# Keys and queries of the first half split by ScalarE casts and minus-identity matmuls, and the first maxima in another order

**Profile.** One profiled execution on the slowest core, in us unless ns is written; L12 is line 12 of the kernel. 1 busy time (PEld: TensorE's weight loads), 2 busy tenths in 40 slices (PEclk: granted clock), 3 DMA queues, 4 the chain that ended last, 5 costly groups with the idle time before them and its releaser, 6 DMA issues.

```text
span 299.3 us, 5526 instructions; the slowest of 8 cores (296.1 to 299.3 us)
## 1 busy us (share of the span) xinstructions
PE 244.5 (82%) x2173; PEld 153.1 (51%) x2173; DVE 187.2 (63%) x433; ACT 138.4 (46%) x238; POOL 73.1 (24%) x110
## 2 busy tenths in 40 slices
PE   3783765767988799959989989858999997999990
PEld 3632534654555233313433423346778885888880
DVE  3669979833579858835887899873347971031126
ACT  2321265376541666526989578655464111021121
POOL 8801091041000431101112122100362432053121
PEclk9995597599999879966999999995899999999998
DMA  6332006016252248435317349700000000000002
GB/s 167 81 82 69 4 11 38 0 53 165 95 95 90 105 125 133 135 116 151 132 41 260 125 108 302 224 3 2 1 4 0 0 2 3 2 0 2 0 0 70
DMA packets 13605, 22.43 MB, mean 75 GB/s; under 512 B 3463, under 2 KB 9767, under 8 KB 13575
## 3 DMA queue, kind: packets, MB, share of 16 engines
q10 hardware_dynamic: 4672, 11.78, 13.0%
q1 hardware_dynamic: 7815, 10.01, 12.7%
q0 software_dynamic: 1088, 0.22, 1.6%
HBM read 18.94 MB, written 3.13 MB: 74 GB/s over the span
## 4 chain that ended last, share of the span: by engine, by line
PE 67%; DVE 11%; ACT 9%; issue 8%; DMA 2%; POOL 1%; ACTq 0%; DVEq 0%; POOLq 0%
PE psum L1656 20%; PE psum L1272 7%; PE psum L1289 7%; PE psum L1231 6%; PE psum L1709 6%; PE psum L798 4%; ACT probabilities L1102 3%; PE psum L842 3%; PE psum L571 2%; PE psum L1745 2%; DMA q_rows<-minus_max_rows 2%; PE psum L537 2%; DVE x L1152 1%; PE psum L810 1%; ACT x L385 1%
## 5 line engine op out<-in xcount | busy, mean ns | idle before, releaser
L1102 ACT ACTIVATE probabilities<-psum 128x1024 f32<-128x1024 f32 (+3 forms) x72 | 51.0, 741 | 28.5 <-PE psum L1272 27.5
L1152 DVE CUSTOM_DVE_ANT_0 x<-psum,causal_mask 128x410 bf16<-128x410 f32 x64 | 39.7, 633 | 17.5 <-PE psum L1231 17.4
L1155 DVE TENSOR_REDUCE max_partial<-psum 128x1 f32<-128x512 f32 (+1 forms) x48 | 29.7, 618 | 10.5 <-PE psum L1231 10.0
L1231 PE MATMUL psum<-k_rows_early,q_rows 100*128 100x154 bf16 (+2 forms) x128 | 32.5, 313 | 3.3 <-DVE max_partial L1152 1.8
L1041 POOL TENSOR_SCALAR_AFFINE_SELECT probabilities<-probabilities 128x256 f32<-128x256 f32 x32 | 14.0, 438 | 73.1 <-ACT probabilities L1102 73.0
L123 POOL TENSOR_TENSOR gated_low<-gated_raw,gated_high 128x512 fp32r<-128x512 f32 x14 | 18.1, 1291 | 48.9 <-DVE gated_high L1613 25.2
L1272 PE MATMUL psum<-q_rows,k_rows_early 103*128 103x512 bf16 (+1 forms) x80 | 25.8, 408 | 4.5 <-DMA q_rows<-minus_max_rows 3.2
L1289 PE MATMUL psum<-probabilities,v_rows 128*32 128x512 f32 (+3 forms) x288 | 28.9, 475 | 0.2
L1656 PE MATMUL psum<-gelu_low,h_T_rounded 128*128 128x512 f32 x64 | 25.0, 391 | 1.6 <-ACT gelu_raw L1504 1.6
L1231 PEld LDWEIGHTS psum<-k_rows_early,q_rows 100*128 100x128 bf16 x128 | 11.6, 101 | 27.1 <-DVE max_partial L1152 12.8
L1656 PE MATMUL psum<-gated_low,h_T_rounded 128*128 128x512 f32 x64 | 25.1, 393 | 0.1
(11 more groups left out here) (231 smaller groups left out, 512.0 us busy)
## 6 DMA issues: line engine op xcount, KB each, us to landing
h_T_raw<-in_h_T ACTq DMA_DIRECT2D x16, 512.0 KB, 5.1
w_T_raw<-in_w_T ACTq DMA_DIRECT2D x6, 512.0 KB, 5.8
k_scratch<-parts SPq DMA_DIRECT2D x4, 384.0 KB, 4.5
x<-in_x SPq DMA_DIRECT2D x1, 1024.0 KB, 7.3
q_scratch<-parts SPq DMA_DIRECT2D x2, 384.0 KB, 8.4
k_rows_early<-k_scratch SPq DMA_DIRECT2D x3, 252.0 KB
q_rows<-q_scratch SPq DMA_DIRECT2D x3, 192.0 KB
k_rows_late<-k_scratch SPq DMA_DIRECT2D x3, 192.0 KB
```

Source lines behind the costliest of these rows:

```text
L1102: act.activation(PR[:, gs % RPS, pr, :, off:512], m.ps[:, b0:b0 + 2, off:512], ACT.Exp).then_inc(e_dn, 1)
L1152: v.tensor_tensor_reduce(masked[k % 2][:, 0:width], bank, m.mask[:, mask:mask + width], 1.0, LOWEST, ALU.add, ALU.max, mxp[:, h, tiles, c] ...
L1155: v.tensor_reduce(mxp[:, h, tiles, c], bank.rearrange("p (a b) -> p a b", a=number), AX_X, ALU.max).then_inc(red, 1)
L1231: mm = nc.tensor.matmul(m.ps[:, bank, col:col + kn], Q[0:MASKED, HG * n + h, P * i:P * i + P], keys(m, MASKED, HG * n + h, k0, kn), start= ...
```

**Timings so far.**

| | before |
|---|---|
| time, median of 3 runs | 300.95 us (299.08 to 301.32) |
| the profiled execution's own time | 301.04 us |
| its span on core 4, the slowest | 299.3 us |
| PE busy | 244.5 us, 82% |
| DVE busy | 187.2 us, 63% |
| ACT busy | 138.4 us, 46% |
| POOL busy | 73.1 us, 24% |

**Computes.**

```python
x = _layernorm(x + _L0_attn_ref(x, A_log, B, C, D, delta, gamma, beta, freq_align, reward))   # long convolution, then a norm
x = _layernorm(x + _L0_xattn_ref(x, ctx, Wq, Wkv, Wout, bout))
x = _layernorm(x + _L0_ffn_ref(x, w1, w2, h1, h2, w3, and their scales))

# _L0_xattn_ref: 16 heads of 16 channels
q = x @ Wq
k, v = split(concat(ctx, x) @ Wkv)
dots = (q @ k.T) * 16 ** -0.5, causal over x, every context key allowed
out = softmax(dots) @ v @ Wout + bout
```

**Change tried.** The first half is now split ahead of the second half's norm. The parts of c0, c1 (context keys), k0, k1 (keys of the first 512 tokens) and qa0, qa1 (queries of the first two own tiles), later also of qb1 and kl1, come without VectorE: ScalarE casts the bank to bf16, TensorE adds minus the identity (or minus four times it, for the scaled queries) times that part to the bank, and ScalarE casts what is left. The queries are projected in two halves of 256 columns. VectorE still splits qb0 and kl0, the second half of the first 8 heads. Values tiles and selections go through one list of turns on two banks. Two units of maxima per head, those that need only qa0, k0 and c0, come first. FRONT, the number of group 1's units ahead of the first scores, goes from 14 to 7, and the rest move into the attention loop. Six and five matmuls whose result is not used are put around the first transposes. Some GpSimd steps, DRAM writes and semaphores are reordered to fit.

```diff
@@ -143,10 +144,12 @@
+    m.minus = m.O[:, 2, :, :].rearrange("p h d -> p (h d)").bitcast(BF16)[:, 0:2 * P].rearrange("p (i n) -> p i n", i=2)
@@ -309,6 +313,12 @@
+        gp.memset(m.minus[:, :, :], 0.0).then_inc(m.ones, 1)
+        gp.wait_ge(m.ones, NO + 3)
+        for i, fill in enumerate((-1.0, -(DH ** 0.5))):
+            gp.affine_select(out=m.minus[:, i, :], in_=m.minus[:, i, :], compare_op=ALU.not_equal, fill=fill,
+                             base=0, pattern=[[-1, P]], channel_multiplier=1).then_inc(m.ones, 1)
@@ -389,13 +399,13 @@
-        first, second, values, copy = m.first_part, m.second_part, m.v_copy, m.selected
-        for step, *args in ((deviation, 0, 0), (deviation, 0, 1), (first, act, 0), (first, act, 1), (deviation, 1, 0),
-                            (deviation, 1, 1), (normalise, 0), (normalise, 1), (values, act, 0), (values, act, 1),
-                            (deviation, 0, 2), (deviation, 0, 3), (high, 0), (high, 1), (deviation, 1, 2), (deviation, 1, 3),
-                            (first, act, 2), (first, act, 3), (normalise, 2), (normalise, 3), (second, act, 0),
-                            (second, act, 1), (second, act, 2), (high, 2), (high, 3), (second, act, 3), (values, act, 2),
-                            (values, act, 3)):
+        context, half, copy = m.context_parts, m.first_half_parts, m.turn_copy
+        for step, *args in ((deviation, 0, 0), (deviation, 0, 1), (context, act, 0), (deviation, 1, 0), (context, act, 1),
+                            (deviation, 1, 1), (normalise, 0), (normalise, 1), (context, act, 2), (copy, act, 0),
+                            (deviation, 0, 2), (deviation, 0, 3), (high, 0), (high, 1), (copy, act, 1), (deviation, 1, 2),
+                            (half, act, 0), (copy, act, 2), (half, act, 1), (deviation, 1, 3), (half, act, 2),
+                            (copy, act, 3), (normalise, 2), (normalise, 3), (copy, act, 4), (copy, act, 5), (high, 2),
+                            (high, 3)):
             step(*args)
@@ -510,12 +520,10 @@
 
-        rest = m.remainder
         for step, *args in ((statistics, 0, 0), (statistics, 0, 1), (centre, 0), (inverse, 0, 0), (centre, 1), (residual, 0),
                             (inverse, 0, 1), (residual, 1), (shifts, 0), (shifts, 1), (statistics, 0, 2), (statistics, 0, 3),
                             (centre, 2), (inverse, 0, 2), (centre, 3), (low, 0), (low, 1), (residual, 2), (inverse, 0, 3),
-                            (residual, 3), (shifts, 2), (shifts, 3), (rest, v, 0), (rest, v, 1), (rest, v, 2), (rest, v, 3),
-                            (low, 2), (low, 3)):
+                            (residual, 3), (shifts, 2), (shifts, 3), (low, 2), (low, 3)):
             step(*args)
@@ -600,6 +608,11 @@
+    def keep_busy(pe, count):
+
+        for _ in range(count):
+            nc.tensor.matmul(m.ps[:, 3, :], m.ident_bf[:, :], m.mask[:, 0:512], start=True, stop=True)
@@ -611,65 +624,69 @@
+    Unit = namedtuple("Unit", "kind mt first cols slot bank")
+    c0, k0, qa0 = Unit("c", 0, 0, CK, 0, 4), Unit("k", 0, 0, 512, 1, 4), Unit("q", 0, 0, 256, 2, 5)
+    c1, k1, qa1 = Unit("c", 1, 0, CK, 3, 5), Unit("k", 1, 0, 512, 4, 0), Unit("q", 1, 0, 256, 5, 1)
+    qb0, kl0 = Unit("q", 0, 256, 256, 2, 2), Unit("k", 0, 512, 512, 6, 3)
+    qb1, kl1 = Unit("q", 1, 256, 256, 5, 6), Unit("k", 1, 512, 512, 7, 7)
+
+    PROJECTED = (c0, c1, k0, qa0, k1, qa1, qb0, kl0, qb1, kl1)
+    CAST = (c0, c1, k0, qa0, qb0, kl0, k1, qa1, qb1, kl1)
+    BY_PE = (c0, c1, k0, qa0, k1, qa1, qb1, kl1)
+    BY_DVE = (qb0, kl0)
...
+    turns = [("v", NT), ("v", NT + 1), ("v", 0), ("v", 1), ("c", 0), ("k", 0), ("qa", 0), ("c", 1), ("k", 1), ("qa", 1)]
+    turns += [(kind, h) for h in (2, 3) for kind in ("c", "k", "qa")]
+    turns += [(kind, h) for h in range(2) for kind in ("qb", "kl")]
+    turns += [("qb", 2), ("kl", 2), ("v", 2), ("v", 3), ("qb", 3), ("kl", 3), ("v", 4), ("v", 5), ("v", 6), ("v", 7)]
...
-    v_plan = [NT, NT + 1] + list(range(NT))
@@ -677,198 +694,222 @@
-        for n in range(4):
-            third_part(gp, n, p3)
...
-        for n in range(6, 8):
-            third_part(gp, n, p3)
...
+    def first_part(act, unit):
+        act.wait_ge(qk_mm, done(unit, PROJECTED))
+        act.activation(part(unit, 0), bank(unit), ACT.Copy, scale=scale(unit)).then_inc(p1, 1)
...
+    def second_part(act, unit):
+        if unit in BY_DVE:
+            act.wait_ge(r1, done(unit, BY_DVE))
+            act.activation(part(unit, 1), rest[:, unit.kind == "k", 0:unit.cols], ACT.Copy).then_inc(p2, 1)
             return
...
+        act.wait_ge(s1, done(unit, BY_PE))
+        act.activation(part(unit, 1), bank(unit), ACT.Copy, scale=scale(unit)).then_inc(p2, 1)
+
+    def third_part(act, unit):
+        act.wait_ge(s2, done(unit, BY_PE))
+        act.activation(part(unit, 2), bank(unit), ACT.Copy, scale=scale(unit)).then_inc(p3, 1)
...
+    def last_parts(act):
+        second_part(act, qb1)
+        second_part(act, kl1)
+        third_part(act, qb1)
+        third_part(act, kl1)
...
+    def take_off(pe, unit, i):
+
+        pe.wait_ge((p1, p2)[i], done(unit, CAST))
+        nc.tensor.matmul(bank(unit), m.minus[:, int(unit.kind == "q"), :], part(unit, i), start=False, stop=True,
+                         skip_group_check=True).then_inc((s1, s2)[i], 1)
...
         pe.wait_ge(m.y_ac, 2)
-        for n in range(2):
-            qk_tile(pe, n)
-        for n in range(2):
-            v_tile(pe, n)
+        project(pe, c0)
+        project(pe, c1)
+        turn(pe, 0, 2)
+        pe.wait_ge(m.ones, NO + 5)
+        for i in range(2):
+            take_off(pe, c0, i)
+            take_off(pe, c1, i)
 
     def first_half(pe):
         pe.wait_ge(m.tr_l, 2)
-        for n in range(2, 4):
-            qk_tile(pe, n)
-        for n in range(2, 4):
-            v_tile(pe, n)
-
-    def select(pe, i):
-        h, n, first, cols = sel_plan[i]
-        pe.wait_ge(*((p3v, n - 3) if n in (4, 5) else (p3, n + 1)))
-        if i >= 2:
-            pe.wait_ge(sel_cp, i - 1)
-        for part in range(3):
-            mm = nc.tensor.matmul(m.ps[0:TR, SEL_BANK[i % 2], 0:cols], m.select[:, 1 if n == 4 else 0, part, h, :],
-                                  parts[:, n, part, 0:cols], start=(part == 0), stop=(part == 2))
-        mm.then_inc(sel_mm, 1)
+        pe.wait_ge(p3, done(c1, BY_PE))
+        project(pe, k0)
+        project(pe, qa0)
+        turn(pe, 2, 4)
+        for unit in (k0, qa0):
+            take_off(pe, unit, 0)
+        project(pe, k1)
+        project(pe, qa1)
+        for unit in (k0, qa0):
+            take_off(pe, unit, 1)
+        pe.wait_ge(m.sel_rd, len(TERM_RUNS) + len(TERMS))
+        turn(pe, 4, 6)
...
     def second_half(pe):
+        turn(pe, 6, 8)
...
+        project(pe, qb0)
+        project(pe, kl0)
+        turn(pe, 8, 10)
+
+    def last_units(pe):
+        pe.wait_ge(turn_cp, len(turns))
+        project(pe, qb1)
+        project(pe, kl1)
+    m.last_units = last_units
@@ -979,7 +1020,14 @@
-    FRONT = 14
+    FRONT = 7
+
+
+    first_order = [NU // HG * h + k for h in range(HG) for k in range(2)]
+    first_order += [NU // HG * h + k for h in range(HG) for k in range(2, NU // HG)]
+
+    def unit_of(n, u):
+        return units[u if n else first_order[u]]
@@ -1004,9 +1052,9 @@
-    bank_of = [i % 6 if i < NU else i % 2 for i in range(NG * NU)]
+    bank_of = [4 + i % 2 if i < 2 * HG else (4, 5, 2, 3)[i % 4] if i < NU else i % 2 for i in range(NG * NU)]
@@ -1180,9 +1227,11 @@
         for u in range(NU):
             unit(0, u)
+            if u == 1:
+                m.remainders(v)
+            if u == 3:
+                m.last_parts_by_vector(v)
         maximum(0)
-        m.remainder(v, 6)
-        m.remainder(v, 7)
         for u in range(FRONT):
             unit(1, u)
@@ -1243,6 +1292,7 @@
             pe.wait_ge(mx, n * 5 + 5)
+            pe.wait_ge(m.turn_cp, m.turns)
@@ -1295,29 +1345,36 @@
-        pe.wait_ge(m.r1, 6)
-        m.select_rows(pe, 6, 10, 4)
-        pe.wait_ge(m.sel_cp, 8)
         for h in range(HG):
-            for u in range(NU // HG * h, NU // HG * (h + 1)):
+            pe.wait_ge(m.turn_cp, 7 + 3 * h)
+            unit(0, 2 * h)
+            unit(0, 2 * h + 1)
+            if h < 2:
+                m.turn(pe, 10 + 3 * h, 13 + 3 * h)
+            else:
+                m.turn(pe, 16 + 2 * (h - 2), 18 + 2 * (h - 2))
+        for h in range(HG):
+            pe.wait_ge(m.turn_cp, (18, 20, 22, 26)[h])
+            for u in range(2 * HG + 5 * h, 2 * HG + 5 * h + 5):
                 unit(0, u)
-            if h == 0:
-                m.late_values(pe, 4, 6, 10)
-                m.select_rows(pe, 10, 14, 6)
-                pe.wait_ge(m.sel_cp, 10)
-            if h == 1:
-                m.late_values(pe, 6, 8, 14)
-                m.select_rows(pe, 14, 16, 8)
-                pe.wait_ge(m.sel_cp, 14)
+            if h < 2:
+                m.turn(pe, 20 + 4 * h, 24 + 4 * h)
```

(92 more changed lines are left out.)

276 lines of the change are left out of this document (101 added, 175 removed).

**Effect.** Run time went up by 2.2%.

| | before | after |
|---|---|---|
| time, median | 300.94 us (299.08 to 301.32) | 307.83 us (305.96 to 308.70) |
| ratio, 95% interval | | 1.0225 (1.0168 to 1.0283) |
| the profiled execution's own time | 301.04 us | 305.96 us |
| span of the slowest core | 299.3 us (core 4) | 304.2 us (core 2) |
| PE, DVE, ACT, POOL busy | 244.5, 187.2, 138.4, 73.1 us | 248.9, 183.8, 141.9, 67.0 us |

The change made the kernel slower by 2.25%, 6.9 us by the medians and 4.9 us between the two profiled executions.

The account below looks back on a forecast made before the run. From the second half's transposes to the first scores, TensorE (waiting for split keys) and, from 90 us, VectorE's maxima were taken to bind. Gains of 1.5, 0.5 and 1 us made 3 us: 298.0 us, range 294.0 to 302.5.

Parts of the forecast that it names:

- The first keys and queries are split while the norms run, and the first maxima are complete 1.5 us earlier: Before attention: early splitting starts VectorE's maxima some 5 us earlier; less added matmuls and a later norm, 1.5 us gained.
- the second half's norm, whose delay was put at 1.5 us: Second half's normalisation on ScalarE stands behind third parts needing both first-half projections; counted as 1.5 us of delay.
- TensorE's idle time from 70 to 75 us: TensorE, busy 2.92 of 5 us while waiting for the keys' split, was to lose this 2.1 us hole.
- Seven units fewer in front bring the scores forward 4.8 us, of which 0.5 us is kept: Before the first scores: seven of group 1's maxima, not 14, at 687 ns each; most of 4.8 us returns in group 0.
- a row of 6.61 us for the DMA of the max rows: At group 0's end: the next group's max rows took 6.61 us by DMA, so most of the 4.8 us comes back.
- The steadier clock gives 1 us: From 100 to 110 us, TensorE's granted clock, before at 0.68 and 0.63, was to be steadier, gaining 1 us.
- The way to the other side: Group 1's later maxima make TensorE wait longer for DMA, then lower clock; with later norm 304 us; slower by over 1%: 0.20.

**Why the prediction was wrong.**

The prediction was 298.0 us, and the measured time 307.8 us, above the range. It carried what the engines gain ahead of attention (1.5 us, and 0.5 us kept of seven units fewer) to the end of the kernel, and counted nothing for a longer wait on the rows that attention's next groups get by DMA. That step failed: these rows came later, the engines waited longer for them, and both terms turned into losses.

**The main cause.** Attention takes the heads in groups of four. While TensorE works on group 0, the query and key rows of groups 1, 2 and 3 come by DMA, and after them the 12 KB of group 1's max rows (minus the maximum of each row, further rows of the queries), all through SyncE's one queue. The change brought the first scores 7.1 us forward (107.2 to 100.1 us, median of 8 cores), but moved the tail of that stream back. The six loads of the early keys of groups 2 and 3 went out from 92.8 us on and not from 86.5, as they wait for a write of keys that are now split later. The last query write, issued 4.7 us sooner, stood behind them and took 11.5 us and not 5.1. So group 2's rows landed at 126.3 us and not at 122.1, and TensorE, which came for their late keys (those of the second 512 tokens) earlier, stood idle for 3.4 to 5.8 us on seven of eight cores, where before one core had waited 3.4 us and one 0.5. On the eighth it waited 6.3 us for the max rows, which took 7.37 us behind group 3's. After the wait the granted clock was 0.50 from 130 to 135 us on five cores, where it had been 1.00 on six before. Group 1's maxima were complete 1.8 us sooner than before, but its max rows were issued 2.9 us later, behind the wait for the late keys. Group 2's maxima came 4.5 us later, the big feed-forward matmuls 5.0 and the end of the median core 4.6, of 4.9 us between the profiled executions.

That the time hangs on this queue was shown by its order alone: with the last two writes issued ahead of the early key loads, group 3's rows landed at 139.8, the max rows at 140.0, and the kernel took 314.8 to 318.3 us; with group 3's loads put behind the max rows as well, these landed at 130.5 and group 2's maxima were complete at 146.6 instead of 158.1 us, until group 3's own lateness took the gain back (315.2 us). No order that was tried brought the changed kernel back to the time before, so the share of the queue in the 6.9 us is read from the traces and not shown by a remedy.

**The first keys and queries are split while the norms run, and the first maxima are complete 1.5 us earlier.** The maxima were complete 2.7 us sooner, more than forecast: the first unit began 7.3 us sooner, not 5, while the second half's norm, whose delay was put at 1.5 us, began 2.3 us later. TensorE's idle time from 70 to 75 us did not go (3.07 us busy of 5 on core 2 after, 2.92 on core 4 before). What failed is that this gain was carried to the end of the kernel. With the rest of the change and 14 units in front, so without the step that follows, the kernel took 305.8 and 308.2 us, over 5 us more than the one before and not 1.5 less, and TensorE waited 3.4 to 8.5 us for group 2's late keys on every core.

**Seven units fewer in front bring the scores forward 4.8 us, of which 0.5 us is kept.** The first half was right and the second failed. Set alone into the kernel before, the number brought the scores forward by just 4.8 us (to 102.4). But group 1's maxima were complete at the same 125.0 us, as the seven units now stand in the loop, its max rows landed at the same 131.4, and TensorE waited for them on all eight cores, by 1.3 to 6.6 us, where two of eight had waited before. On the core where it stood still for 3.5 us its clock fell to 0.50. That kernel took 303.6 to 307.8 us, 1.9% more than the one before. In the changed kernel with the number put back to 14 the max rows landed at 131.5 us, 3.7 us sooner than with 7, and the median core's span was 299.0 and 301.8 us in two executions (301.8 to 304.0 with 7), though the slowest core left the kernel at 305.8 and 308.2 us. So the seven units cost the typical core some 3 us of the 7; as for the time of the slowest core, either part of the change alone is enough to lose about 5 us.

**How the row was misread.** The prediction had a row of 6.61 us for the DMA of the max rows in the kernel before, and took it for the latency of a DMA that follows the maxima. On that core TensorE's own wait was 3.2 us, and on the median core the DMA took 2.8 us. The last rows of group 3 landed there at 130.5 us and the max rows at 130.7: most of the 6.61 us was the queue ahead of it. Issued into an emptier queue, the same 12 KB took 2.2 to 2.6 us on seven of eight cores (with group 3's loads behind it). Where the queue is full, sooner maxima can't shorten such a wait; it ends when the transfers ahead have drained. The Trainium skill, page "DMA: Bandwidth & Descriptors", section "Queues, rings and completion order", says that on each DMA engine the descriptors of one queue are taken in ring order, and that completion is still not first in, first out for the issuing engine. With the ring order the trace agrees: on no core of the kernels that issued the max rows last did they land ahead of group 3's rows, and in the one that issued them first they came at 130.5 us against 156.4.

**The steadier clock gives 1 us.** It did not come. From 100 to 110 us the mean granted clock of the median core was 0.83 after and 0.81 before, and core 2 had 0.87 and 0.50 where core 4 had 0.68 and 0.63 before; from 130 to 135 us the clock was clearly lower than before, as said above.

**The way to the other side.** A longer wait for the DMA of the max rows with the lower clock after it, at 304 us, was named and is what happened in outline. It was priced too low: it counted the three slots in the loop and a later norm, and neither the late keys of group 2 nor the queue.

**What was refuted, and what stays open.** Beginning the early loads as soon as before (86.8 us) brought group 2's rows 2.3 us forward and group 3's 0.5 us, and 307.7 to 311.4 us as time: the late write of the keys is not the main cause by itself. A weight load put back to where it had been changed nothing (group 3 at 134.4 us, one execution). From the last query write's landing to group 3's took 21.1 us after and 21.2 before, by the median of each core's own difference, so in this pair group 3's rows are late along with that write; why it took 22.3 us with the early loads sent sooner, and why group 2's rows took 14.0 us from that landing and not 12.5, wasn't found. The profiled pair shows 4.9 us; the other 2 us of the medians' 6.9 lie in executions without a profile, and the profiled one of the kernel before was on the long side of its kind. Whether the split by ScalarE and minus the identity costs anything by itself wasn't separated: with 14 units in front the median core's span was 299.0 and 301.8 us, and 296.2 in the mean before, but the order of the queue differs there too. Two remedies were not tried: turning group 1's max rows ahead of group 2's first units, and sending those 12 KB from another engine's queue.

**What to carry to other kernels.**

Before work is brought forward, look at what ends the next wait, and whether that is an engine or a queue: a small DMA whose wait ends with the landing of large transfers issued before it is bound by them, and engines that come sooner only wait longer, here with the clock at half afterwards. Look at the engine's own idle time, and on all cores: the duration of a DMA on one core (6.61 us) said little of what was waited for it (3.2 us there, nothing on most cores). Move the producer and the order of the queue together, since data that are ready sooner land no sooner behind six loads. Test by order: moving the issues of one queue adds no work to any engine, and shows which transfers the critical path hangs on. But a write put ahead of ready loads also holds them until its data are there, here by 7 us.

**What the runs showed of the hardware.**

The same transfer took very different times by what stood ahead of it in its queue: a write of 384 KB to DRAM 2.6 us (the changed kernel at 76.6 us) or 11.4 us (at 99.1, behind six loads), and 12 KB of max rows about 2.4 us or 11.9 us. After a stretch from 130 to 135 us in which TensorE worked 1.46 us the granted clock was 0.50 in the next, fully busy one, and after one with 3.75 us it stayed at 1.00. Between these, the rows of that execution don't sort by busy time: after 3.14 us the next was 0.66 on one core, after 3.20 us it was 1.00 on another. With waits of different length on the eight cores, the spans of this one execution lay between 295.7 and 301.8 us.
